# Cross-attention and frequency FFN on one core: statistics of the first norm for two tiles at once, and the query's bias through TensorE with both fp16 parts read from PSUM

## The chip, the cores and the metric

One NeuronCore of a Trainium2 chip runs the kernel. The metric is device time in microseconds of one execution. Before the change it was 755.85 us, the median of three runs (755.44 to 758.63).

## What is computed

Eight sequences of 1024 rows with 512 features (`x`), and for each sequence 64 context rows. The layer is cross-attention with 16 heads of 32 features, then a linear map that is written as a product in frequency space:

```python
x = x + attention(layernorm(x), ctx, ctx)        # q = n @ Wq.T + bq; k, v from ctx; softmax; @ Wo.T + bo
x = x + real(ifft(fft(layernorm(x)) @ W)) + bias # W = w_real + i w_imag
```

`layernorm` subtracts the row mean and divides by sqrt(variance + 1e-5). All inputs and the output are fp32.

## The kernel before

The 8192 rows are 64 tiles of 128 rows; a tile has its rows on the 128 partitions. The setup (about 100 us) turns the context into keys and values, the weights into scaled fp16 pairs, and the frequency map into one 512x512 matrix. Then all five engines run through the 64 tiles.

Matrix products keep fp32-like accuracy with fp16 operands: each operand is split into a high part (its fp16 value) and a low part (the remainder), and three products (high-high, high-low, low-high) are summed in PSUM (`PASSES`). So for each of the query, output and FFN products one tile takes 12 products of 128x128 with 512 columns. Values, scores (`ps_s`) and the sums of the values (`ps_o`) have smaller ones. An operand's parts are brought into the layout that TensorE wants by DMA transposes that SP issues.

The order on each engine is written out by hand. `staged((lag, stage), ...)` gives a step: in step k an engine runs each listed stage for tile k - lag, in the listed order, and `steps` repeats this, in a loop over the sequences but for the first and last. Each engine works in its own order and waits on semaphores; `due` is that wait. A stage with lag -2 is two tiles ahead of lag 0.

What a tile goes through, with the lines:
- VectorE takes mean and variance (`stat1`, L817; `moments1`, L821), GpSimd makes 1/sqrt (`deviation`, L402 and L405) and minus mean times it (`shift_of`, L415), ScalarE norms the row (`first_norm`, L549) and makes the high part (`n1_high`), GpSimd the low part (`n1_rest`, L383).
- TensorE multiplies with Wq (`queries`, L1040). VectorE scales the product and adds the bias, into SBUF (`take_q`, L799), ScalarE makes the high part (`q_high`), GpSimd the low part (`q_rest`, L383 with tile `q_parts`). One PSUM bank, `ps_q`, holds the product; TensorE waits for `q_kept` before it writes it again.
- TensorE makes the scores (L1027), VectorE the row maximum (`maximum`, L805) and the subtraction (`shift`, L811, tile `shifted`), ScalarE the exponential (`exponentials`, L575) and its high part (`p_high`, L581), VectorE the remainder (`p_rest`, L839). There is one buffer `shifted` and one `prob`.
- Values (L1053), the division by the sum (`reciprocals`, L825; `take_o`, L831), parts, output product (L1065), residual (L851), the second norm (L856, L860, L555), the FFN product (L1076) and the result (L789). GpSimd adds the two biases to the rows (L442, L430) beside this.

The orders around the change, ahead of it, are on ScalarE `first_norm`, `place_keys`, `exponentials`, `p_high`, `n1_high`, `second_norm`, `n2_high`, `o_high`, `q_high`; on VectorE `stat1`, `result`, `maximum`, `shift`, `reciprocals`, `take_q`, `take_o`, `o_rest`, `residual`, `moments1`, `p_rest`, `stat2`, `moments2`; on TensorE `scores`, `queries`, `values`, `project`, `forward`; on GpSimd `n2_rest`, `n1_rest`, `deviation2`, `add_bo`, `q_rest`, `add_bias`, `deviation1`.

## Time and profile before

| | |
|---|---|
| median of three runs | 755.85 us |
| profiled execution, its own time | 755.07 us |
| its span | 753.3 us |
| busy: TensorE, VectorE, ScalarE, GpSimd | 674.3, 617.7, 431.2, 608.0 us |
| mean granted TensorE clock | 0.986 |
| share of the DMA engines that SP's queue took | 97.7% |

Times in the rows are microseconds from the start of the span unless marked ns. PE is TensorE, DVE is VectorE, ACT is ScalarE, POOL is GpSimd, SPq is SP issuing DMAs. A row of a timeline gives the start, the duration, the instruction with output and inputs, and in brackets the idle time of its engine just before it and what ended it. Neighbours on one engine may overlap by up to 0.1 us. A busy TensorE is not TensorE at its peak, since products are pipelined.

### The profile page before, as it was taken

How to read it: one execution, taken by the hardware profiler on the slowest of the kernel's cores; microseconds unless marked ns; L12 is line 12 of the kernel's file. 1: busy time of each engine (PE TensorE's matmuls, PEld its weight loads, DVE VectorE, ACT ScalarE, POOL GpSimd, SP SyncE). 2: the span in 40 equal slices, each digit the busy share in tenths (PEclk: the TensorE clock that was granted, in tenths of full speed). 3: DMA queues.
4: the chain of work that ended last, by engine and by line, in shares of the span. 5: the costliest groups of instructions: out<-in, count | busy, mean ns of one | idle time of the engine just before them, and what ended most of it. 6: DMA issues, size and time to landing. Idle time of an engine off the chain costs nothing.

```text
span 753.3 us, 18810 instructions
## 1 busy us (share of the span) xinstructions
PE 674.3 (90%) x6332; PEld 361.0 (48%) x6332; DVE 617.7 (82%) x930; ACT 431.2 (57%) x581; POOL 608.0 (81%) x729
## 2 busy tenths in 40 slices
PE   5899766898989999999999999999999999999886
PEld 4788533444445444444444444444444444455432
DVE  2688659999998988888888888888888988889952
ACT  3453565656666665656566656565666666555521
POOL 3145788799998999999999999899989999995553
PEclk9999998999999999999999999999999999999998
DMA  9463599999999999999999999999999999999982
GB/s 274 176 167 114 105 173 174 194 185 215 217 202 219 211 211 213 210 214 216 215 209 214 207 205 213 209 211 218 213 212 208 203 210 217 185 199 190 176 168 84
DMA packets 427908, 147.91 MB, mean 196 GB/s; under 512 B 413792, under 2 KB 415456, under 8 KB 427744
## 3 DMA queue, kind: packets, MB, share of 16 engines
q1 hardware_dynamic: 427872, 147.44, 97.7%
q8 instruction: 21, 0.34, 0.2%
q14 instruction: 15, 0.12, 0.0%
HBM read 26.28 MB, written 16.78 MB: 57 GB/s over the span
## 4 chain that ended last, share of the span: by engine, by line
POOL 32%; PE 26%; issue 15%; DVE 11%; DMA 10%; ACT 3%; SPq 2%; POOLq 1%; DVEq 0%; ACTq 0%
POOL q_parts L383 8%; POOL n_parts L383 7%; PE ps_ffn L1076 7%; PE ps_proj L1065 7%; DMA n2T<-n_parts 7%; POOL rows L430 6%; PE ps_q L1040 6%; POOL rstd L405 4%; POOL vareps L402 2%; DVE most L805 2%; DMA oT<-o_parts 2%; PE ps_o L1053 2%; POOL rows L442 2%; PE ps_s L1027 1%; DVE shifted L811 1%
## 5 line engine op out<-in xcount | busy, mean ns | idle before, releaser
L1076 PE MATMUL ps_ffn<-ffn,n2T 128*128 128x512 f16 x768 | 178.4, 382 | 34.1 <-DMA n2T<-n_parts 33.2
L1040 PE MATMUL ps_q<-WqT,n1T 128*128 128x512 f16 x768 | 181.6, 387 | 2.4 <-DVE q_sum L799 2.4
L1065 PE MATMUL ps_proj<-WoT,oT 128*128 128x512 f16 x768 | 176.3, 379 | 8.2 <-DMA oT<-o_parts 8.2
L383 POOL TENSOR_TENSOR n_parts<-n,n_parts 128x512 f16<-128x512 f32 x128 | 149.7, 1187 | 16.9 <-ACT n_parts L474 15.8
L1076 PEld LDWEIGHTS ps_ffn<-ffn,n2T 128*128 128x128 f16 x768 | 71.1, 98 | 139.7 <-DMA n2T<-n_parts 48.0
L549 ACT ACTIVATE n<-rows,minus_mean,rstd 128x512 f32 (+1 forms) x64 | 52.0, 813 | 148.7 <-POOL minus_mean L415 148.6
L575 ACT ACTIVATE prob<-shifted,factors 128x1024 f32<-128x1024 f32 x64 | 73.4, 1148 | 85.9 <-DVE shifted L811 85.9
L383 POOL TENSOR_TENSOR q_parts<-q_sum,q_parts 128x512 f16<-128x512 f32 x64 | 119.0, 1860 | 0.0
L1040 PEld LDWEIGHTS ps_q<-WqT,n1T 128*128 128x128 f16 x768 | 71.1, 99 | 85.5 <-issue 9.6
L1065 PEld LDWEIGHTS ps_proj<-WoT,oT 128*128 128x128 f16 x768 | 70.6, 98 | 85.3 <-DMA oT<-o_parts 6.3
L839 DVE SCALAR_TENSOR_TENSOR prob_parts<-prob,prob_parts 128x1024 f16<-128x1024 f32 x64 | 89.3, 1395 | 3.0 <-ACT prob_parts L581 2.9
L405 POOL TENSOR_TENSOR rstd<-vareps,minus_half 128x1 f32<-128x1 f32 x128 | 72.4, 566 | 18.3 <-POOL vareps L402 3.1
L430 POOL TENSOR_TENSOR rows<-rows,bias_rows 128x512 f32 (+1 forms) x64 | 85.8, 1341 | 0.0
L789 DVE SCALAR_TENSOR_TENSOR rows<-ps_ffn,factors,rows 128x512 f32 (+1 forms) x64 | 47.8, 747 | 46.2 <-POOL rows L430 32.2
L474 ACT ACTIVATE n_parts<-n 128x512 f16<-128x512 f32 x128 | 79.6, 622 | 6.8 <-DMA n1T<-n_parts 4.1
L442 POOL TENSOR_TENSOR rows<-rows,bo_rows 128x512 f32 (+1 forms) x64 | 81.0, 1266 | 0.1
L811 DVE TENSOR_TENSOR shifted<-ps_s,most 128x1024 f32<-128x1024 f32 x64 | 78.4, 1225 | 2.7
L805 DVE TENSOR_REDUCE most<-ps_s 128x16 f32<-128x1024 f32 x64 | 77.7, 1214 | 2.6 <-PE ps_s L1027 2.6
L851 DVE SCALAR_TENSOR_TENSOR rows<-ps_proj,factors,rows 128x512 f32 (+1 forms) x64 | 48.0, 750 | 26.6 <-PE ps_proj L1065 26.3
L581 ACT ACTIVATE prob_parts<-prob 128x1024 f16<-128x1024 f32 x64 | 67.6, 1057 | 3.0
L415 POOL TENSOR_SCALAR minus_mean<-moments,rstd 128x1 f32<-128x1 f32 x128 | 47.3, 370 | 19.6 <-POOL rstd L405 16.4
L1053 PEld LDWEIGHTS ps_o<-value_blocks,probT 128*128 128x128 f16 x1536 | 55.0, 97 | 14.6 <-DMA probT<-prob_parts 0.3
(132 smaller groups left out, 841.3 us busy)
## 6 DMA issues: line engine op xcount, KB each, us to landing
rows<-in_x_dram SPq DMA_DIRECT2D x32, 512.0 KB, 4.3
out_dram<-rows SPq DMA_DIRECT2D x32, 512.0 KB, 3.6
key_stack<-ffn SPq DMA_DIRECT2D x12, 128.0 KB, 2.7
raw<-in_ctx_dram SPq DMA_DIRECT2D x1, 1024.0 KB, 6.2
raw<-in_L_xattn_Wk_dram SPq DMA_DIRECT2D x4, 256.0 KB, 7.6
raw<-in_L_xattn_Wv_dram SPq DMA_DIRECT2D x1, 1024.0 KB, 10.4
wide<-cos_sin_dram SPq DMA_DIRECT2D x1, 1024.0 KB, 12.6
raw<-n_L_ffn_w_freq_real_dram SPq DMA_DIRECT2D x2, 512.0 KB, 9.4
```

Source lines behind the costliest of these rows:

```text
L383: return pool.tensor_tensor(to, whole, high, ALU.subtract)
L405: pool.tensor_tensor(rstd[:, norm, slot], vareps[:, norm, slot], minus_half[:], ALU.pow).then_inc(done, 1)
L430: pool.tensor_tensor(row, row, bias_rows[:], ALU.add).then_inc(x2b_made, 1)
L442: pool.tensor_tensor(row, row, bo_rows[:], ALU.add).then_inc(xb_made, 1)
L474: return act.activation(to, whole, ACT.Copy)
L575: act.activation(prob[:], shifted[:].rearrange("p h n -> p (h n)"), ACT.Exp, scale=factors[:, SCORES:SCORES + 1]).then_inc(p_made, 1)
L805: dve.tensor_reduce(most[:, t % 2], scores, AX.X, ALU.max).then_inc(s_max, 1)
L811: dve.tensor_tensor(shifted[:], scores, most[:, t % 2].unsqueeze(2).to_broadcast([P, HEADS, KEYS]), ALU.subtract).then_inc(s_shifted, 1)
L839: dve.scalar_tensor_tensor(out=prob_parts[:, t % 2, LOW], in0=prob[:], scalar=2.0 ** P_GAIN, in1=prob_parts[:, t % 2, HIGH], op0=ALU.mult, ...
L1040: last = pe.matmul(ps_q[:], n1T[:, t % 2, left, c], WqT[:, right, :, c, :], start=(c == 0 and i == 0), stop=(c == C - 1 and i == 2))
L1065: last = pe.matmul(ps_proj[:], oT[:, t % 2, left, c], WoT[:, right, :, c, :], start=(c == 0 and i == 0), stop=(c == C - 1 and i == 2))
L1076: last = pe.matmul(ps_ffn[:], n2T[:, t % 2, left, c], ffn[:, right, c], start=(c == 0 and i == 0), stop=(c == C - 1 and i == 2))
```

## The change

Three things change.

1. The first norm's statistics. GpSimd's `deviation1` runs for odd tiles only and then handles two tiles with each instruction, on two columns: variance plus eps, minus mean, the power, and a product. VectorE's statistics (`stat1`, `moments1`) and this stage move one step earlier, to lag -7. The small tiles `moments`, `vareps`, `rstd` and `minus_mean` hold 8 tiles instead of 4.
2. The query's bias. In the setup the bias, scaled to the product's units, is split in two fp32r parts, one on the lower and one on the upper 64 partitions (`bq_parts`), and GpSimd builds a matrix with ones in row 0 and row 64 (`pick_rows`). TensorE starts each query sum with one more product of these two, 128x128 with 512 columns in fp32r. SP waits for `pick_rows` before it loads the output bias, whose tile GpSimd used for it.
3. The query's parts. `take_q` and its tile `q_sum` go. ScalarE's `q_high` reads `ps_q` with a scale, right behind `p_high` in its order instead of last. The low part moves from GpSimd to VectorE, where `take_q` stood: one `scalar_tensor_tensor` of `ps_q` and the high part. TensorE now waits for `q_lo` before it writes `ps_q` again. The columns of Wq and bq are given in another order, so that both read `ps_q` straight.

The loads of `x` wait in addition for the second `part_lo`. The diff, cut:

```diff
@@ SP
+            sp.wait_ge(rows_picked, 1)
             sp.dma_start(bo_rows[:], bo.partition_broadcast(P)).then_inc(rows_in, 16)
...
                         sp.wait_ge(cols_lo, 8)
+                        sp.wait_ge(part_lo, 2)
@@ GpSimd
+            pool.memset(bo_rows[:, :P], 0.0).then_inc(ones_row, 1)
+            pool.wait_ge(ones_row, 1)
+            for head in range(2):
+                pool.memset(bo_rows[head * KEYS:head * KEYS + 1, :P], 1.0).then_inc(ones_row, 1)
+            pool.wait_ge(ones_row, 3)
+            pool.tensor_copy(pick_rows[:], bo_rows[:, :P]).then_inc(rows_picked, 1)
...
             def deviation1(b, t):
-                deviation(b, t, x_moments, x_var_eps, x_rstd, 0)
-                shift_of(b, t, x_rstd, x_shift, 0)
+                if t % 2 == 1:
+                    both = slice(t % TPB - 1, t % TPB + 1)
+                    due(pool, (x_moments, at(b, t) + 1), alone=True)
+                    pool.tensor_scalar(vareps[:, 0, both], moments[:, 0, both, 1], EPS, 2.0 ** (-2 * LN_GAIN),
+                                       ALU.add, ALU.mult).then_inc(x_var_eps, 1)
+                    pool.tensor_scalar(minus_mean[:, 0, both], moments[:, 0, both, 0], -1.0, None,
+                                       ALU.mult).then_inc(x_var_eps, 1)
+                    due(pool, (x_var_eps, 2 * rounds(b, t) + 2), alone=True)
+                    pool.tensor_tensor(rstd[:, 0, both], vareps[:, 0, both], minus_half[:], ALU.pow).then_inc(x_rstd, 1)
+                    due(pool, (x_rstd, rounds(b, t) + 1), alone=True)
+                    pool.tensor_tensor(minus_mean[:, 0, both], minus_mean[:, 0, both], rstd[:, 0, both],
+                                       ALU.mult).then_inc(x_shift, 1)
...
-            def q_rest(b, t):
-                due(pool, (q_hi, at(b, t) + 1), alone=True)
-                parts_of = q_parts[:, t % 2].rearrange("p g u a d -> p a u g d")
-                rest(parts_of[:, LOW], q_sum[:, t % 2].rearrange("p (u g d) -> p u g d", u=2, d=HD),
-                     parts_of[:, HIGH]).then_inc(q_lo, 1)
-            step = staged((7, n2_rest), (-4, n1_rest), (6, deviation2), (-2, add_bo), (-1, q_rest), (7, add_bias),
-                          (-6, deviation1))
+            step = staged((7, n2_rest), (-4, n1_rest), (6, deviation2), (-2, add_bo), (7, add_bias),
+                          (-7, deviation1))
@@ ScalarE
             def first_norm(b, t):
-                due(act, (x_shift, at(b, t) + 1))
+                due(act, (x_shift, rounds(b, t) + 1))
...
             def q_high(b, t):
-                due(act, (q_kept, at(b, t) + 1))
+                due(act, (q_made, at(b, t) + 1))
                 due(act, (q_turned[t % 2], rounds(b, t) * 16))
...
-                high(q_parts[:, t % 2, :, :, HIGH].rearrange("p g u d -> p u g d"),
-                     q_sum[:, t % 2].rearrange("p (u g d) -> p u g d", u=2, d=HD)).then_inc(q_hi, 1)
+                act.activation(q_parts[:, t % 2, :, :, HIGH].rearrange("p g u d -> p (g u) d"),
+                               ps_q[:].rearrange("p (h d) -> p h d", d=HD), ACT.Identity, bias=0.0,
+                               scale=factors[:, QUERY:QUERY + 1]).then_inc(q_hi, 1)
-            step = staged((-5, first_norm), (-1, place_keys), (1, exponentials), (1, p_high), (-5, n1_high), (6, second_norm),
-                          (6, n2_high), (3, o_high), (-2, q_high))
+            step = staged((-5, first_norm), (-1, place_keys), (1, exponentials), (1, p_high), (-2, q_high), (-5, n1_high), (6, second_norm),
+                          (6, n2_high), (3, o_high))
@@ VectorE
-                dve.tensor_scalar(bq_rows[:], bq_rows[:], gains[:, 1, PB:PB + 1], None, ALU.mult).then_inc(query_ready, 1)
+                link(dve.tensor_scalar(bq_rows[:], bq_rows[:], gains[:, 1, PQ:PQ + 1], 2.0 ** LN_GAIN, ALU.mult, ALU.mult))
+                link(dve.tensor_copy(bq_parts[:], bq_rows[:]))
+                low = slice(P // 2, P)
+                dve.tensor_tensor(bq_parts[low], bq_rows[low], bq_parts[low].bitcast(F32), ALU.subtract).then_inc(query_ready, 1)
...
-                due(dve, (q_made, at(b, t) + 1))
-                due(dve, (q_lo, at(b, t) - 1))
-                dve.scalar_tensor_tensor(out=q_sum[:, t % 2], in0=ps_q[:], scalar=factors[:, QUERY:QUERY + 1], in1=bq_rows[:],
-                                         op0=ALU.mult, op1=ALU.add).then_inc(q_kept, 1)
+                due(dve, (q_hi, at(b, t) + 1))
+                parts_of = q_parts[:, t % 2].rearrange("p g u a d -> p a (g u) d")
+                dve.scalar_tensor_tensor(out=parts_of[:, LOW], in0=ps_q[:].rearrange("p (h d) -> p h d", d=HD),
+                                         scalar=factors[:, QUERY:QUERY + 1], in1=parts_of[:, HIGH],
+                                         op0=ALU.mult, op1=ALU.subtract).then_inc(q_lo, 1)
...
-            step = staged((-6, stat1), (8, result), (1, maximum), (1, shift), (3, reciprocals), (-2, take_q),
-                          (3, take_o), (4, o_rest), (5, residual), (-6, moments1), (1, p_rest), (5, stat2),
+            step = staged((-7, stat1), (8, result), (1, maximum), (1, shift), (3, reciprocals), (-2, q_rest),
+                          (3, take_o), (4, o_rest), (5, residual), (-7, moments1), (1, p_rest), (5, stat2),
                           (5, moments2))
...
             spread_values()
+            step(0, -7)
             step(0, -6)
             spectrum(7)
@@ TensorE, queries
+                    pe.wait_ge(rows_picked, 1)
+                    pe.wait_ge(query_ready, 3)
...
-                due(pe, (q_kept, at(b, t)))
+                due(pe, (q_lo, at(b, t)))
+                pe.matmul(ps_q[:], pick_rows[:], bq_parts[:], start=True, stop=False)
                 for c in range(C):
                     for i, (left, right) in enumerate(PASSES):
                         last = pe.matmul(ps_q[:], n1T[:, t % 2, left, c], WqT[:, right, :, c, :],
-                                         start=(c == 0 and i == 0), stop=(c == C - 1 and i == 2))
+                                         start=False, stop=(c == C - 1 and i == 2))
```

## Rows read from the trace of the kernel before

**Rows 1.** Page, part 4: the chain that ended last, shares by engine.

```profile
POOL 32%; PE 26%; issue 15%; DVE 11%; DMA 10%; ACT 3%; SPq 2%; POOLq 1%; DVEq 0%; ACTq 0%
```

**Rows 2.** Stretches on all engines, busy us (instructions), granted clock, DMA share, GB/s.

```profile
100.00:120.00 20.00, 13.28 (x188) 7.31 (x188) 15.72 (x18) 13.21 (x15) 16.53 (x16) 0.84 0.98 191
200.00:300.00 100.00, 94.47 (x926) 46.63 (x925) 89.40 (x133) 62.04 (x84) 91.30 (x109) 1.00 1.08 212
```

**Rows 3.** Timeline of GpSimd, 301 to 322 us: start, duration, instruction, idle before.

```profile
311.79 2.14 POOL L383 TENSOR_TENSOR q_parts<-q_sum,q_parts 128x512 f16<-128x512 f32 x1
...
315.25 0.19 POOL L402 TENSOR_SCALAR vareps<-moments 128x1 f32<-128x1 f32 x1
...
316.39 0.26 POOL L415 TENSOR_SCALAR minus_mean<-moments,rstd 128x1 f32<-128x1 f32 x1 [0.17 <-POOL rstd L405]
```

**Rows 4.** Timeline of VectorE: a shift, then one tile, and a later remainder.

```profile
317.45 1.23 DVE L811 TENSOR_TENSOR shifted<-ps_s,most 128x1024 f32<-128x1024 f32 x1
...
396.88 1.23 DVE L811 TENSOR_TENSOR shifted<-ps_s,most 128x1024 f32<-128x1024 f32 x1
...
398.18 0.66 DVE L799 SCALAR_TENSOR_TENSOR q_sum<-ps_q,factors,bq_rows 128x512 f32<-128x512 f32 x1
...
400.23 0.75 DVE L851 SCALAR_TENSOR_TENSOR rows<-ps_proj,factors,rows 128x512 f32 x1 [0.19 <-PE ps_proj L1065]
...
400.99 1.49 DVE L839 SCALAR_TENSOR_TENSOR prob_parts<-prob,prob_parts 128x1024 f16<-128x1024 f32 x1
...
404.95 0.75 DVE L789 SCALAR_TENSOR_TENSOR rows<-ps_ffn,factors,rows 128x512 f32 x1 [0.93 <-POOL rows L430]
...
406.86 1.23 DVE L811 TENSOR_TENSOR shifted<-ps_s,most 128x1024 f32<-128x1024 f32 x1
...
450.85 1.19 DVE L839 SCALAR_TENSOR_TENSOR prob_parts<-prob,prob_parts 128x1024 f16<-128x1024 f32 x1
```

**Rows 5.** Groups by line and shape, 200 to 600 us: busy, mean ns, idle.

```profile
L839 DVE SCALAR_TENSOR_TENSOR prob_parts<-prob,prob_parts 128x1024 f16<-128x1024 f32 x41 | 56.2, 1371 | 0.0
...
L817 DVE BATCH_NORM_STATS2 stats<-rows 128x6 f32 x40 | 27.8, 694 | 4.9 <-issue 4.0
```

**Rows 6.** Timeline of ScalarE, 301 to 322 us.

```profile
318.79 1.15 ACT L575 ACTIVATE prob<-shifted,factors 128x1024 f32<-128x1024 f32 x1 [0.99 <-DVE shifted L811]
320.05 1.06 ACT L581 ACTIVATE prob_parts<-prob 128x1024 f16<-128x1024 f32 x1
321.01 0.61 ACT L474 ACTIVATE n_parts<-n 128x512 f16<-128x512 f32 x1
```

**Rows 7.** Groups by line and shape, 20 to 60 us.

```profile
L956 PE MATMUL ps_q<-turned 128*128 128x512 f32 x12 | 2.9, 389 | 0.0
...
L517 ACT ACTIVATE keys<-ps_q,bk_cols 128x512 f32<-128x512 f32 x2 | 1.4, 690 | 1.5 <-PE ps_q L956 1.5
```

**Rows 8.** Timeline of TensorE: query products at two clocks.

```profile
120.06 4.65 PE L1040 MATMUL ps_q<-WqT,n1T 128*128 128x512 f16 x12
...
156.08 2.76 PE L1040 MATMUL ps_q<-WqT,n1T 128*128 128x512 f16 x12
```

**Rows 9.** Timeline of VectorE: the shifts of tiles 0, 7, 61 and 62.

```profile
102.36 1.23 DVE L811 TENSOR_TENSOR shifted<-ps_s,most 128x1024 f32<-128x1024 f32 x1
...
158.75 1.23 DVE L811 TENSOR_TENSOR shifted<-ps_s,most 128x1024 f32<-128x1024 f32 x1
...
691.95 1.22 DVE L811 TENSOR_TENSOR shifted<-ps_s,most 128x1024 f32<-128x1024 f32 x1
...
699.33 1.22 DVE L811 TENSOR_TENSOR shifted<-ps_s,most 128x1024 f32<-128x1024 f32 x1
```

**Rows 10.** Timelines of the setup: VectorE, SP's queue, TensorE.

```profile
57.42 3.33 DVE L701 SCALAR_TENSOR_TENSOR parts<-raw,gains,parts 128x2048 f16<-128x2048 f32 x1
...
63.20 1.31 SPq L333 DMA_DIRECT2D rows<-in_x_dram  x3
...
100.02 1.04 PE L1027 MATMUL ps_s<-batch_keys,qT 64*128 64x64 f16 x32 [4.11 <-DMA qT<-q_parts]
```

More of the change, by code:

```diff
@@ L396, in spectrum_rest, with deviation2 @@
                      spectra[:, n % 2, HIGH, n // 2].bitcast(F32)).then_inc(g_lo, 1)
-            def deviation(b, t, moments_made, sum_made, done, norm):
-                slot = slice(t % 4, t % 4 + 1)
-                due(pool, (moments_made, at(b, t) + 1), alone=True)
-                pool.tensor_scalar(vareps[:, norm, slot], moments[:, norm, t % 4, 1:2], EPS, 2.0 ** (-2 * LN_GAIN),
-                                   ALU.add, ALU.mult).then_inc(sum_made, 1)
-                due(pool, (sum_made, at(b, t) + 1), alone=True)
-                pool.tensor_tensor(rstd[:, norm, slot], vareps[:, norm, slot], minus_half[:], ALU.pow).then_inc(done, 1)
+            def deviation2(b, t):
+                slot = slice(t % TPB, t % TPB + 1)
+                due(pool, (x2_moments, at(b, t) + 1), alone=True)
+                pool.tensor_scalar(vareps[:, 1, slot], moments[:, 1, slot, 1], EPS, 2.0 ** (-2 * LN_GAIN),
+                                   ALU.add, ALU.mult).then_inc(x2_var_eps, 1)
+                due(pool, (x2_var_eps, at(b, t) + 1), alone=True)
+                pool.tensor_tensor(rstd[:, 1, slot], vareps[:, 1, slot], minus_half[:, 0:1], ALU.pow).then_inc(x2_rstd, 1)
+                due(pool, (x2_rstd, at(b, t) + 1), alone=True)
+                pool.tensor_scalar(minus_mean[:, 1, slot], moments[:, 1, slot, 0], rstd[:, 1, slot], -1.0,
+                                   ALU.mult, ALU.mult).then_inc(x2_shift, 1)
             def n2_rest(b, t):
@@ L409, in n2_rest @@
                 rest(n2_parts[:, t % 2, LOW], n2[:, t % 2], n2_parts[:, t % 2, HIGH]).then_inc(n2_lo, 1)
-            def shift_of(b, t, deviation_made, done, norm):
-                slot = slice(t % 4, t % 4 + 1)
-                due(pool, (deviation_made, at(b, t) + 1), alone=True)
-                pool.tensor_scalar(minus_mean[:, norm, slot], moments[:, norm, t % 4, 0:1], rstd[:, norm, slot], -1.0,
-                                   ALU.mult, ALU.mult).then_inc(done, 1)
-            def deviation1(b, t):
-                deviation(b, t, x_moments, x_var_eps, x_rstd, 0)
-                shift_of(b, t, x_rstd, x_shift, 0)
-            def deviation2(b, t):
-                deviation(b, t, x2_moments, x2_var_eps, x2_rstd, 1)
-                shift_of(b, t, x2_rstd, x2_shift, 1)
+            def deviation1(b, t):
+                if t % 2 == 1:
[10 more added lines that the diff above has]
+                                       ALU.mult).then_inc(x_shift, 1)
             def add_bias(b, t):
@@ L790, in result, with q_rest @@
                                          op0=ALU.mult, op1=ALU.add).then_inc(y_made, 1)
-            def take_q(b, t):
+            def q_rest(b, t):
                 if t == 0 and isinstance(b, int):
@@ L1119, in given @@
         args.append(nc.dram_tensor(name, a.shape, _mybir.dt.from_np(a.dtype), kind="ExternalInput").ap())
+    by_half = _np.arange(inputs["L0_xattn_bq"].size).reshape(2, 8, -1).transpose(1, 0, 2).ravel()
     for name in _INS:
-        given(f"in_{name}_dram", _np.ascontiguousarray(inputs[name]))
+        laid = inputs[name][by_half] if name in ("L0_xattn_Wq", "L0_xattn_bq") else inputs[name]
+        given(f"in_{name}_dram", _np.ascontiguousarray(laid))
     width = inputs["x"].shape[-1]
```

30 lines of the change are left out of this document (16 added, 14 removed).

## The prediction

> **What bounds the kernel now.** I read the page first: its chain of waits gives GpSimd the largest share and TensorE the next [rows 1]. Then the stretches: from 200 us on VectorE, GpSimd and TensorE are each busy for 89 to 94 of 100 us [rows 2], so no share alone names the bound, and any engine that is made to wait two or three microseconds per tile becomes it. Then one tile in order of time. GpSimd goes round almost without a gap: the query's remainder takes 2.14 us, one norm's deviation and shift 1.40 us (315.25 to 316.65) [rows 3]. VectorE's only long waits in a round are 0.93 us for GpSimd's bias sum and 0.19 us for TensorE [rows 4]. ScalarE does the exponential the moment VectorE's shift is done, then the high part of the probabilities, then the first norm's high part, each directly behind the last [rows 6]. The shifts of tiles 7 and 61 start 533.2 us apart: 54 intervals of 9.87 us [rows 9]. GpSimd sets them.
>
> **What the change takes away.** On GpSimd the query's remainder goes: 2.1 us per tile [rows 3]. Of two first-norm deviations (1.4 us each) one set stays for two tiles, about 0.6 us per tile less. GpSimd's round would be 9.87 - 2.1 - 0.6 = 7.2 us, far from the bound. If nothing else moved, TensorE would come next: busy 94.5 of 100 us is 9.3 us per tile, and the bias product adds one fp32r product, 0.24 us by 2.9 us for 12 (0.39 us if its whole length showed) [rows 2, 7]: 9.6 to 9.7 us.
>
> **What it adds: a ring of waits between VectorE and ScalarE.** This decides. Before, VectorE took the query from PSUM right behind the reciprocals, 1.30 us after the shift's start [rows 4]; it needed only TensorE, which had finished. Now VectorE's piece at that place is the low part, and it waits for ScalarE's high part of the same tile. On ScalarE that stands behind the exponential and the high part of the probabilities of the same step, and the exponential waits for the very shift that VectorE has just made. Both engines take their work in order. So in each step: shift(t) on VectorE, exponential(t), p_high(t), q_high(t+3) on ScalarE, q_rest(t+3) on VectorE, and behind it everything else of VectorE's step until shift(t+1). No buffer lets either engine slip past the other; a ring has to close once per tile. Its length:
> - shift start to exponential start, when ScalarE waits: 317.45 to 318.79 in the trace, 1.34 us (the exponential's row shows that it waited for the shift) [rows 4, 6];
> - exponential to p_high 1.26 us, p_high to the next ScalarE piece 0.96 us [rows 6];
> - q_high: 0.69 us is what a 128x512 read of PSUM with a per-partition bias took [rows 7], 0.61 us a high part out of SBUF [rows 6]; I take 0.66 us, and 0.06 us for the semaphore. Together q_rest starts 4.3 us after the shift, instead of 1.3 us;
> - q_rest to the next shift: from the query's taking to the next shift 8.68 us passed (398.18 to 406.86) [rows 4]. Off that come the waits, 0.19 and 0.93 us, with 0.17 us of overlap between neighbours that they had hidden: 7.4 us. The remainder of the probabilities in it took 1.49 us there; it takes 1.19 us at best and 1.37 us on average [rows 4, 5], so 7.1 to 7.4 us. First-norm statistics that start late with no releaser ("issue") cost 4.0 us over 40 tiles, 0.1 us each [rows 5]. The new piece reads PSUM and writes 512 fp16 elements, where the old one wrote 512 fp32 in 0.66 us; the like shape per element (1.19 us for 1024) says no more, 0 to 0.1 us. I take 7.3 us.
>
> Ring: 4.3 + 7.3 = 11.6 us per tile, between 11.3 and 12.0, against 9.87 us.
>
> The Trainium skill, SBUF — State Buffer, section Who interferes with whom, says that a VectorE instruction with two SBUF inputs shares a read interface with GpSimd, and one with at most one SBUF input does not. The spread of 1.19 to 1.49 us for one shape fits it. By that rule alone, with GpSimd idle over a third of the time, the probabilities' remainder would always run at its best; the ring would be 11.3 us and the kernel 845 us. By the mean row it is 11.6 us. I keep the mean, as GpSimd's n2 and n1 remainders fall just beside it in every second step.
>
> **What lies beside the ring.** TensorE needs 9.6 us and gets 11.6. The bias product is hidden with 2 us to spare. The query's PSUM is now held until q_rest, and TensorE writes it again only in its next step. Scores of that tile come three steps later. GpSimd's pair of statistics waits for VectorE's second tile; ScalarE needs it behind about 6.7 us of its own work counted from the shift, and it lies ready at about 8.3 us, so ScalarE's first norm waits about 1.6 us, ends 3 us before the next shift (2 us where it also places keys), and costs nothing. SP's load of a pair of tiles used to start two steps ahead of their statistics and now starts one ahead; that is 11 us for a landing of 4.3 us (median on the page).
>
> **Ends.** Setup: one more statistics piece, 0.69 us, and its aggregation stand on VectorE ahead of the last spectrum: 0.8 us on the chain [rows 5]. The loads' new wait is for a piece that ends at 60.7 us, before the first load at 63.2 us: nothing [rows 10]. The bias takes three VectorE pieces instead of one, 0 to 1 us more (twice the 0.5 us that a piece of 512 elements a lane takes), in front of a wait for ScalarE that hides most: 0.2 us. SP's new wait for GpSimd's row pattern (GpSimd has nothing else from 7 to 25 us) and the pattern's few small pieces: nothing. First shift +1 us. Scores of tile 0 waited for the query's transpose, not for the query [rows 10], and still do. From shift 0 to shift 7 the ring is not yet full: 7.9, 10.2 (the FFN matrix's remainder is in it), 8.5, 9.1, 10.5, 10.5, 11.3 us, built from the same spacings. The first is 4.3 for the way to q_rest, and 0.6, 0.1, 1.1, 0.6 and 1.2 for q_rest, an aggregation, the remainder, a statistics piece and the maximum; the output's two pieces add 0.6 each as they start, the residual with the second statistics 1.4, the result 0.7. That is 68.0 us against 56.4 us [rows 9], +11.6 us. Shifts 7 to 61: 54 x (11.6 - 9.87) = +93.4 us. After tile 61 no query is left, and the intervals were already VectorE's own, 7.4 us [rows 9]: 0.
>
> Sum, against the profiled execution's own 755.07 us (span 753.3 us, and 0.8 us under the runs' median): 755.1 + 1 + 11.6 + 93.4 = 861 us.
>
> **Rivals.**
> - *GpSimd's relief counts, faster.* It holds if q_high can be done ahead of the exponential's wait, so that the low part never waits; then TensorE's 9.65 us is the interval and 61 x 0.22 = 13 us are won: 742 us. For it: GpSimd heads the chain [rows 1]. Against: the order on ScalarE in the diff. It decides from the point where q_rest starts under 2.6 us after the shift.
> - *It comes out even:* the ring closes, but VectorE's pieces behind it start so promptly that 4.3 + 5.6 us suffice. It needs 1.7 us less VectorE work than any row shows: 755 us.
> - *TensorE's clock falls and TensorE sets the time.* With 2 us idle in each step. In 100 to 120 us, where it was busy 13.3 of 20 us, the granted clock was 0.84, and twelve query products took 4.65 us instead of 2.76 [rows 2, 8]; 1.2 and 2.4 GHz are its levels. 9.6 / 0.84 = 11.4 us still fits the ring; from a mean of 0.83 down it decides. At 0.80 the step is 12.0 us: 755 + 12.6 + 54 x 2.13 = 883 us; at 0.75 it is 12.8 us and 926 us. The Trainium skill, TensorE: Matmul & The Clock Gate, section A second HAM failure mode, says that frequent small idle stretches between groups of products can make the clock swing; in 200 to 300 us here it stayed at 1.00 with idle of about 0.6 us per tile. I keep it as a rival of small weight.
>
> **Chances.** The ring at 11.3 to 12.0 us: 0.84, 845 to 883 us. TensorE's clock: 0.05, 883 to 926 us. A kernel slower by half of that, since some wait that I put on the ring overlaps: 0.04, near 755 + 53 = 808 us. Even: 0.02. Faster: 0.05. Time 861 us, range 838 to 890 us. A measurement of this kernel tells 0.5% from no change: faster 0.05, within 0.02, slower 0.93.
>
> **What would show it.** In the changed kernel's steady stretch: an idle of about 2.7 us in front of VectorE's new PSUM piece, ended by ScalarE's query part; shifts 11.6 us apart; GpSimd busy near 56% (9.1 us per tile less 2.1 and 0.5, of 11.6) and VectorE near 75%; ScalarE's query part directly behind p_high, 3.6 us after the shift's start; TensorE idle about 2 us per step. The forecast is wrong if shifts come under 11 us apart, if that idle is under 2 us, or if the clock in the steady stretch is under 0.85.

## The result, and the profile after

The changed kernel takes 884.04 us (median of four runs, 882.12 to 885.75) against 756.75 us of the kernel before beside it: a ratio of 1.168, 95% interval 1.164 to 1.172. The profiled execution took 882.12 us, its span 880.3 us; that is 127.0 us over the span before. Forecast were 861 us and 838 to 890. Every ratio in this document is of undisturbed executions alone: one of the four with nineteen added instructions (775.05 us) counts as disturbed, so it is in that run's median but not in its ratio.

The page of the changed kernel, in its parts: busy time, queue of the instruction fetches, the chain that ended last by engine, and two groups with their idle time and its releaser.

```profile
span 880.3 us, 18689 instructions
...
PE 723.0 (82%) x6396; PEld 382.7 (43%) x6396; DVE 617.3 (70%) x932; ACT 433.5 (49%) x581; POOL 496.3 (56%) x605
...
q1 hardware_dynamic: 427872, 147.44, 83.6%
q8 instruction: 66, 1.08, 0.5%
...
DVE 40%; issue 23%; ACT 13%; PE 12%; DMA 6%; POOL 3%; DVEq 2%; ACTq 1%; SPq 1%; POOLq 0%
...
L810 DVE SCALAR_TENSOR_TENSOR q_parts<-ps_q,factors,q_parts 128x512 f16<-128x512 f32 x64 | 47.8, 747 | 163.0 <-ACT q_parts L597 162.9
...
L851 DVE SCALAR_TENSOR_TENSOR prob_parts<-prob,prob_parts 128x1024 f16<-128x1024 f32 x64 | 90.3, 1411 | 0.2 <-ACT prob_parts L588 0.2
```

The chain that was GpSimd's [rows 1] is now VectorE's, and the new line L810, the query's low part, stands with 163 us of idle in front of it, all of it for ScalarE's high part. One line has no counterpart in anything that I forecast: 66 packets of instructions, where the page before has 21.

The same tile on two engines, VectorE first, then ScalarE (start, duration, instruction, idle before it and its releaser).

```profile
394.99 1.23 DVE L823 TENSOR_TENSOR shifted<-ps_s,most 128x1024 f32<-128x1024 f32 x1
396.13 0.25 DVE L837 RECIPROCAL per_sum<-ps_o 128x16 f32<-128x16 f32 x1
399.09 0.75 DVE L810 SCALAR_TENSOR_TENSOR q_parts<-ps_q,factors,q_parts 128x512 f16<-128x512 f32 x1 [2.72 <-ACT q_parts L597]
...
400.95 0.74 DVE L863 SCALAR_TENSOR_TENSOR rows<-ps_proj,factors,rows 128x512 f32 x1
...
401.70 1.19 DVE L851 SCALAR_TENSOR_TENSOR prob_parts<-prob,prob_parts 128x1024 f16<-128x1024 f32 x1
402.81 0.69 DVE L868 BATCH_NORM_STATS2 stats<-rows 128x6 f32 x1
...
404.49 0.73 DVE L800 SCALAR_TENSOR_TENSOR rows<-ps_ffn,factors,rows 128x512 f32 x1
405.14 1.22 DVE L817 TENSOR_REDUCE most<-ps_s 128x16 f32<-128x1024 f32 x1
406.38 1.23 DVE L823 TENSOR_TENSOR shifted<-ps_s,most 128x1024 f32<-128x1024 f32 x1
...
413.11 1.62 DVE L851 SCALAR_TENSOR_TENSOR prob_parts<-prob,prob_parts 128x1024 f16<-128x1024 f32 x1
```

```profile
396.25 1.15 ACT L582 ACTIVATE prob<-shifted,factors 128x1024 f32<-128x1024 f32 x1 [5.78 <-DVE shifted L823]
397.42 1.06 ACT L588 ACTIVATE prob_parts<-prob 128x1024 f16<-128x1024 f32 x1
398.39 0.67 ACT L597 ACTIVATE q_parts<-ps_q,factors 128x512 f16<-128x512 f32 x1
...
404.66 0.81 ACT L556 ACTIVATE n<-rows,minus_mean,rstd 128x512 f32 x1 [3.20 <-POOL minus_mean L436]
```

Here the ring is to be read off: shift at 394.99, exponential at 396.25, p_high at 397.42, q_high at 398.39, q_rest at 399.09 after 2.72 us of nothing, the next shift at 406.38. q_rest stands 4.10 us behind the shift where the query was taken 1.30 us behind it [rows 4]. In the regular stretches the intervals go 11.40, 11.70, 11.40, 11.70: 11.55 us, against 9.87. Which of the two it is goes mostly by the remainder L851: 1.19 us in this step and 1.62 us in the next (at 413.11 us). GpSimd's own remainders run beside it in every second step only:

```profile
401.95 1.00 POOL L429 TENSOR_SCALAR vareps<-moments 128x2 f32<-128x2 f32 x1 [5.42 <-DVE moments L833]
...
412.50 3.25 POOL L393 TENSOR_TENSOR n_parts<-n,n_parts 128x512 f16<-128x512 f32 x2 [1.92 <-ACT n_parts L481]
```

Where 127.0 us lie, by the starts of the shifts (in the order first shift, 0 to 7, 7 to 61, 61 to the end of the span; the columns of the variants are used below):

| kernel | first shift | 0 to 7 | 7 to 61 | rest | span |
|---|---|---|---|---|---|
| before | 102.36 | 56.39 | 533.20 | 61.3 | 753.3 |
| forecast | +1 | +11.6 | +93.4 | 0 | +106 |
| changed | +4.83 | +13.3 | +105.9 | +3.0 | +127.0 |
| changed, padded | +5.9 | +13.3 | +92.0 | +1.0 | +112.2 |
| q_rest late, padded | +5.7 | +10.4 | -16.4 | -0.8 | -1.2 |
| q_high first, padded | +5.8 | +5.1 | -14.9 | +3.0 | -1.1 |
| statistics alone | +3.1 | +0.2 | -12.0 | +1.5 | -7.2 |
| before, placed as the changed | -0.1 | -0.2 | +41.9 | +1.2 | +42.9 |

Between tiles 7 and 61 the mean interval is 639.1 / 54 = 11.84 us, not 11.55. Nearly all of the difference sits at five places, one per turn of the loop (a turn covers eight tiles; in the padded kernel below, where these five places are quiet, the mean is 11.58 us), where two long intervals follow each other, such as 15.48 and 13.31, or 14.33 and 12.49. TensorE's timeline at the turn near 270 us, and its waits of that kind in front of the scores between 200 and 700 us (in total, times, longest; PEld is its loading of weights):

```profile
266.65 0.26 PE L1040 MATMUL ps_s<-batch_keys,qT 64*128 64x64 f16 x6 [2.61 <-issue]
270.27 0.87 PE L1040 MATMUL ps_s<-batch_keys,qT 64*128 64x64 f16 x26 [3.35 <-issue]
...
271.67 4.22 PE L1056 MATMUL ps_q<-WqT,n1T 128*128 128x512 f16 x12
...
PEld ps_s L1040 <- issue: 44.8, 47, 3.7
...
PE ps_s L1040 <- issue: 24.8, 10, 3.6
```

Thirty-two small products of one tile's scores are cut in two, with 2.61 and 3.35 us ahead of the parts in which TensorE waited for nothing that a semaphore shows. The starts of the 66 fetches say what for: in the kernel before none falls between 220.7 and 630.7 us, in the changed kernel nine fall into each of five turns, and 66 less 21 is 5 times 9. TensorE fetches its loop's instructions again each time round.

The Trainium skill, Runtime: NRT & Kernel Launch, section Instruction fetch mechanics, says that instructions come in blocks of 256, that TensorE's instruction memory holds 2048, and that a taken branch whose target is outside the current window of two blocks has to wait until the target is fetched. The packets agree in size (1.08 MB in 66 is 16 KB each), and the place agrees, the turn. The window of two does not: by it both kernels would fetch at every turn, and the one before doesn't. The changed loop has 1574 TensorE instructions, the one before 1558; both are under 2048, so by number alone neither had to be fetched again. What decides became the subject of half of the runs.

### The profile page after: what moved, and what is told of

The parts are those of the page before. It is cut to its first block, busy times and chain, and to the rows that moved or that the text cites. A ratio compares the mean times of both kernels' runs of the same rounds, so it can differ in the third digit from the quotient of the medians.

```text
span 880.3 us, 18689 instructions
## 1 busy us (share of the span) xinstructions
PE 723.0 (82%) x6396; PEld 382.7 (43%) x6396; DVE 617.3 (70%) x932; ACT 433.5 (49%) x581; POOL 496.3 (56%) x605
## 3 DMA queue, kind: packets, MB, share of 16 engines
q8 instruction: 66, 1.08, 0.5%
## 4 chain that ended last, share of the span: by engine, by line
DVE 40%; issue 23%; ACT 13%; PE 12%; DMA 6%; POOL 3%; DVEq 2%; ACTq 1%; SPq 1%; POOLq 0%
DVE shifted L823 8%; ACT prob L582 7%; DVE most L817 7%; ACT q_parts L597 4%; DVE stats L868 4%; DVE rows L863 4%; DVE o_rows L843 4%; DVE o_parts L680 4%; DVE rows L800 3%; PE ps_ffn L1092 3%; DMA n2T<-n_parts 3%; PE ps_proj L1081 2%; PE ps_q L1056 2%; DVE prob_parts L851 2%; DMA oT<-o_parts 2%
## 5 line engine op out<-in xcount | busy, mean ns | idle before, releaser
L1092 PE MATMUL ps_ffn<-ffn,n2T 128*128 128x512 f16 x768 | 187.4, 396 | 65.1 <-DMA n2T<-n_parts 64.0
L393 POOL TENSOR_TENSOR n_parts<-n,n_parts 128x512 f16<-128x512 f32 x128 | 173.9, 1376 | 89.2 <-ACT n_parts L481 89.2
L1056 PE MATMUL ps_q<-WqT,n1T 128*128 128x512 f16 x768 | 189.2, 399 | 0.0
L810 DVE SCALAR_TENSOR_TENSOR q_parts<-ps_q,factors,q_parts 128x512 f16<-128x512 f32 x64 | 47.8, 747 | 163.0 <-ACT q_parts L597 162.9
L1092 PEld LDWEIGHTS ps_ffn<-ffn,n2T 128*128 128x128 f16 x768 | 73.7, 101 | 174.5 <-DMA n2T<-n_parts 81.4
L429 POOL TENSOR_SCALAR vareps<-moments 128x2 f32<-128x2 f32 x32 | 29.1, 909 | 186.4 <-DVE moments L833 186.3
L556 ACT ACTIVATE n<-rows,minus_mean,rstd 128x512 f32 (+1 forms) x64 | 51.6, 806 | 99.8 <-POOL minus_mean L436 99.8
L851 DVE SCALAR_TENSOR_TENSOR prob_parts<-prob,prob_parts 128x1024 f16<-128x1024 f32 x64 | 90.3, 1411 | 0.2 <-ACT prob_parts L588 0.2
L443 POOL TENSOR_TENSOR rows<-rows,bias_rows 128x512 f32 (+1 forms) x64 | 81.3, 1270 | 0.0
L1040 PE MATMUL ps_s<-batch_keys,qT 64*128 64x64 f16 x2048 | 43.6, 194 | 30.6 <-issue 24.8
L1040 PEld LDWEIGHTS ps_s<-batch_keys,qT 64*128 64x128 f16 x2048 | 35.3, 97 | 59.5 <-issue 55.1
L562 ACT ACTIVATE n<-rows,minus_mean,rstd 128x512 f32 (+1 forms) x64 | 51.4, 802 | 17.6 <-POOL minus_mean L417 17.6
```

What stands on the lines that cost most here:

```text
L393: return pool.tensor_tensor(to, whole, high, ALU.subtract)
L443: pool.tensor_tensor(row, row, bias_rows[:], ALU.add).then_inc(x2b_made, 1)
L851: dve.scalar_tensor_tensor(out=prob_parts[:, t % 2, LOW], in0=prob[:], scalar=2.0 ** P_GAIN, in1=prob_parts[:, t % 2, HIGH], op0=ALU.mult, ...
L1040: last = pe.matmul(ps_s[:, half, KEYS * g:KEYS * g + KEYS], qT[of_head, t % 2, g], batch_keys[of_head, t // 4 % 2, kind, g], start=(kind = ...
L1056: last = pe.matmul(ps_q[:], n1T[:, t % 2, left, c], WqT[:, right, :, c, :], start=False, stop=(c == C - 1 and i == 2))
L1092: last = pe.matmul(ps_ffn[:], n2T[:, t % 2, left, c], ffn[:, right, c], start=(c == 0 and i == 0), stop=(c == C - 1 and i == 2))
```

## The experiments

Two theories were tested, each against rivals. Theory of the ring: the 11.55 us are the closed chain shift, exponential, p_high, q_high, q_rest, and the rest of VectorE's step. Rivals: the bias product on TensorE, TensorE's clock. Theory of the fetches: the excess at the turns comes from where TensorE's loop lies in its program, and not from what it does. Positions and lengths below are counted in TensorE's compiled instructions; the padding is increments of a semaphore that nothing waits for.

**q_high ahead of the exponentials.**

```diff
-            step = staged((-5, first_norm), (-1, place_keys), (1, exponentials), (1, p_high), (-2, q_high), ...
+            step = staged((-5, first_norm), (-1, place_keys), (-2, q_high), (1, exponentials), (1, p_high), ...
```

> The changed kernel with one move: ScalarE takes the query's high part ahead of the exponential instead of behind p_high. Ring theory: VectorE's wait of 2.72 us in front of its low part goes, the regular interval falls from 11.55 us to TensorE's own 9.6 to 9.7 us, and with the stalls of TensorE's instruction fetch left in (some 20 to 30 us in all) the kernel takes 765 to 785 us. Rival, TensorE's work or clock sets the time: the interval stays near 11.5 us, 870 us or more. Rival, VectorE's new piece itself is the cost: 0.1 us per tile at most would be saved.

Measured 811.01 us, ratio 1.076 (1.072 to 1.079). The ring is cut, and the interval falls to about 9.95 us, yet the time misses the range by far, and 66 fetches with long turns (15.48 and 12.88 us, 14.31 and 11.98) stayed. The waits of ScalarE between 200 and 600 us:

```profile
ACT q_parts L597 <- DMA qT<-q_parts: 94.8, 32, 4.8
...
ACT q_parts L597 <- PE ps_q L1056: 48.1, 4, 13.2
```

q_high now waits for the transfer that transposes the query two tiles earlier out of the same buffer. Whether that or the fetches held the time stayed open until the same order ran with padding, below.

**The bias product left out** (the query's bias is missing from the computation).

```diff
-                pe.matmul(ps_q[:], pick_rows[:], bq_parts[:], start=True, stop=False)
```

> The changed kernel without the bias product on TensorE (the query's bias is left out of the computation), all else as it is. Theory that the eight added products in TensorE's loop body make it fetch its instructions again at each turn of the loop: the 16 KB fetches fall from 66 to about 21, the long intervals at the turns (12 to 15.5 us) become 11.6 to 12, and the kernel takes 860 to 866 us instead of 884; the regular interval stays 11.55 us. Rival, the product's own time counts: the regular interval falls by 0.24 us and the turns stay, 868 us by another way. Rival, the turns' stalls are the ring's: nothing changes there, 880 us or more.

Measured 863.08 us, ratio 1.144 (1.141 to 1.148). The regular intervals stay at 11.40 and 11.70 us to the hundredth. The saving lies elsewhere: 21 fetches instead of 66, and turns of 12.35 and 11.75 us, 14.0 us less between tiles 7 and 61 (5.4 us more are saved behind tile 61, and why was not followed). Against the padded kernel, which keeps the product and fetches as little, shifts 7 to 61 take the same: 625.16 and 625.18 us. So the product costs nothing there, and two instructions less per tile in TensorE's program (the product and its weight load: 1558 again, from 1965) removed the refetching.

**The changed kernel, padded.** Nothing of the work changes; the loop stands 60 instructions later.

```diff
+            for _ in range(60):
+                pe.sem_inc(pad, 1)
             pe.wait_ge(ident_in, 16)
```

> The changed kernel with 60 semaphore increments put at the head of TensorE's program, where it waits for its first data anyway. The loop body keeps its 1574 instructions of 64 bytes but starts at instruction 2045 instead of 1985. Theory A, the number of 16 KB blocks that the loop body touches decides: from 2045 it touches one block fewer, the fetches fall to about 21 and the kernel takes 860 to 866 us. Theory B, the length of the body decides: 66 fetches and 884 us stay.

Measured 868.07 us, ratio 1.150 (1.148 to 1.153): 16 us less than the changed kernel, from sixty instructions more. The page shows 22 fetches, and the waits of TensorE's products for "issue" at the scores are gone from its list. The table above puts 13.9 of 14.8 us of span between tiles 7 and 61. This run also answers the rival of TensorE's clock. Here is the stretch from 240 to 740 us (busy time of TensorE, its weight loads, VectorE, ScalarE, GpSimd, then granted clock, DMA share, GB/s):

```profile
240.00:740.00 500.00, 420.52 (x3996) 207.47 (x3994) 372.38 (x559) 262.38 (x354) 313.09 (x386) 1.00 0.85 180
```

With the clock at its upper level throughout, the intervals are still 11.40 and 11.70 us.

**q_rest behind p_rest on VectorE, padded as well.** One entry of VectorE's order moves.

```diff
-            step = staged(..., (3, reciprocals), (-2, q_rest), (3, take_o), ..., (1, p_rest), (5, stat2), ...
+            step = staged(..., (3, reciprocals), (3, take_o), ..., (1, p_rest), (-2, q_rest), (5, stat2), ...
```

> The changed kernel with the padding of the run before (60 increments) and with VectorE's low part of the query moved behind the remainder of the probabilities; ScalarE's order stays. Ring theory: the high part is ready about 4.2 us after the shift and VectorE comes for it at about 5.2 us, so nothing waits; the interval is TensorE's, 9.6 to 9.7 us, or a little more where the loads come late (VectorE's own round is 8.7 us), and the kernel takes 745 to 765 us. Rival, the change costs more than the ring (clock, PSUM held long, late loads): 800 us or more, as with the high part ahead of the exponential (811 us).

Measured 754.19 us, ratio 0.9995 (0.997 to 1.002). VectorE's timeline of one tile, and the stretches of all engines:

```profile
302.40 1.22 DVE L824 TENSOR_TENSOR shifted<-ps_s,most 128x1024 f32<-128x1024 f32 x1
...
305.70 0.75 DVE L864 SCALAR_TENSOR_TENSOR rows<-ps_proj,factors,rows 128x512 f32 x1 [0.59 <-PE ps_proj L1084]
...
306.46 1.19 DVE L852 SCALAR_TENSOR_TENSOR prob_parts<-prob,prob_parts 128x1024 f16<-128x1024 f32 x1
307.57 0.75 DVE L811 SCALAR_TENSOR_TENSOR q_parts<-ps_q,factors,q_parts 128x512 f16<-128x512 f32 x1
...
311.66 1.22 DVE L824 TENSOR_TENSOR shifted<-ps_s,most 128x1024 f32<-128x1024 f32 x1
...
300.00:400.00 100.00, 99.77 (x974) 51.14 (x972) 94.36 (x137) 63.65 (x85) 74.02 (x97) 1.00 1.06 220
400.00:500.00 100.00, 100.00 (x983) 51.10 (x982) 93.02 (x138) 65.45 (x90) 72.94 (x92) 1.00 1.06 221
```

q_rest starts 5.2 us behind the shift and waits for nothing; the work stays the same, and 113 us of span against the padded kernel are gone, all of its 112 over the kernel before. TensorE is busy for all of 100 us: it is the bound, at 9.5 us per tile (308.01 to 317.53 us, scores to scores), of which the bias product takes 0.34 to 0.35 us from its start to the next product's.

**The same move without the padding.**

> The changed kernel with VectorE's piece q_rest moved behind p_rest, and without the padding at the head of TensorE's program; it leaves nothing out. With the padding the same order took 754 us. Theory of the ring: the move alone takes the ring away, so the regular interval is about 9.5 us, bounded by TensorE; theory of blocks: the loop stands where the changed kernel's does, so some 60 to 70 fetches and 3 to 5 us lost at each of five turns: 770 to 780 us. Rival: the padding did nothing of its own here, 754 us; or the move alone does not help and the time stays above 840 us.

Measured 811.93 us, ratio 1.076 (1.072 to 1.079). The sign is as expected, the size isn't: the sixty idle instructions are worth 57.7 us here, not 16 to 26, with 66 fetches and turns of 15.43 and 13.70 us.

**q_high first, padded.**

> The changed kernel with ScalarE's q_high ahead of the exponentials, as in the run that took 811 us, and with the sixty increments at the head of TensorE's program, so that its loop reaches into 7 blocks. It leaves nothing out. Theory of blocks: 22 fetches, turns like the rest, 811 less 15 to 20 us: 790 to 797 us; the regular interval stays near 9.95 us, which is what q_high's wait for the query's transposing transfer leaves. Rival: the long turns of that run belong to the new order itself and stay: 808 to 812 us.

Measured 753.57 us, ratio 0.997 (0.995 to 0.999), under the range. The fetches alone had made 57.4 us of the 811, and the interval falls with them from 9.95 us to about 9.6. My reading that the wait for the query's transfer set that interval has fallen: q_high waits for it here too (115.6 us over 42 tiles between 200 and 600 us), and costs nothing, as TensorE is the bound.

**The kernel before, moved by 37 and by 19 instructions.** Is it only the place?

```diff
+            for _ in range(37):        # and 19 in the other run
+                pe.sem_inc(pad, 1)
```

> The kernel before with 37 semaphore increments at the head of TensorE's program, so that its loop body, still 1558 instructions, ends at instruction 3559, where the changed kernel's ends. Theory A, position decides whether TensorE's instructions stay: 16 KB fetches rise from 21 to 60 to 70, the turns of the loop stall TensorE by some 6 us, and the kernel takes 775 to 790 us. Theory B, the body's length decides: 21 fetches and 755 us.

With 37: 757.95 us, ratio 1.003 (1.001 to 1.006), 21 fetches: no effect. The expectation had looked at the loop's end alone. Counted in blocks that the loop reaches into, with an offset that is worked out in the last section, 37 leave it at 7, as the start moves out of its block too; a count of 8 is had with 19.

> The kernel before, with nineteen increments of an unused semaphore at the head of TensorE's program, so that its loop (1558 instructions) stands 19 instructions later than in the kernel before and 18 earlier than in the run with 37. It leaves nothing out. Theory of blocks: whether TensorE fetches its instructions again in every turn of the loop goes by how many blocks of 256 instructions the loop reaches into. By the positions of the programs so far it is 7 for the kernel before, for the run with 37 and for every padded kernel of the changed loop, and 8 only for the changed kernel and for the one with q_high first. With 19 the end has passed into a further block and the start hasn't left the first: 8. So about 60 to 70 fetches of instructions in the profile where the kernel before has 21, intervals at the turns of the loop 2 to 5 us longer than the rest, and 770 to 785 us. Rival: only the changed loop's length of 1574 instructions with its place matters, or the earlier gain of the padding came from something else: then 755 to 758 us, 21 fetches, and turns like the rest (10.1 us).

With 19: 767.55 us (757.56 to 775.05), ratio 1.010 (1.003 to 1.017), 30 fetches: under the range and far from 60 fetches. TensorE's timeline at the one turn that fetched, and the page's line of the queue:

```profile
319.14 0.39 PE L1030 MATMUL ps_s<-batch_keys,qT 64*128 64x64 f16 x7 [3.61 <-issue]
323.30 0.87 PE L1030 MATMUL ps_s<-batch_keys,qT 64*128 64x64 f16 x25 [3.77 <-issue]
324.10 5.07 PE L1043 MATMUL ps_q<-WqT,n1T 128*128 128x512 f16 x12
...
q8 instruction: 30, 0.49, 0.3%
```

The turn shows the same stall, 3.61 and 3.77 us, in a kernel that has nothing of the change; its two intervals are 16.70 and 12.47 us, 9.4 us over two regular ones of 9.87. The other four turns are clean. So the count of blocks says where it can happen; it doesn't say that it happens each time. Of the other executions one took 757.6 us, as if no turn had fetched, and one 766.6 us, as if one had; only the profiled one (768.5 us) shows it.

**The kernel before, placed as the changed kernel.** Two increments at the head and two in each tile's queries bring its loop to 1985 to 3559, exactly where the changed kernel's stands.

```diff
+                pe.sem_inc(pad, 1)
+                pe.sem_inc(pad, 1)
                 due(pe, (n1_turned[t % 2], rounds(b, t) * 16 + 16))
```

> The kernel before, nothing of the change in it, with two increments of an unused semaphore at the head of TensorE's program and two more in the queries' piece of each tile, so that its loop of 1574 instructions stands at the very place, 1985 to 3559, where the changed kernel's stands. It leaves nothing out. The run with nineteen increments fetched again at one turn of five only, so the count of blocks alone is not the whole rule; this run asks whether place and length of TensorE's program are all that is needed, whatever the kernel. Theory of the place: 60 to 70 fetches of instructions, every turn of the loop about 9 us longer (what the one refetching turn of that run cost), 755 plus 5 times 9 = 795 to 810 us. Rival: the changed kernel refetches for something else in it (its order, its timing, VectorE's shorter program), and this run shows 21 to 30 fetches and 755 to 768 us.

Measured 797.81 us, ratio 1.055 (1.052 to 1.059): within what was expected. Its timeline of TensorE at a turn, stretches around it, and the page's line:

```profile
238.94 0.27 PE L1030 MATMUL ps_s<-batch_keys,qT 64*128 64x64 f16 x6 [1.85 <-issue]
242.96 0.87 PE L1030 MATMUL ps_s<-batch_keys,qT 64*128 64x64 f16 x26 [3.76 <-issue]
243.77 5.20 PE L1045 MATMUL ps_q<-WqT,n1T 128*128 128x512 f16 x12
...
239.00:243.00 4.00, 0.24 (x8) 0.12 (x10) 0.00 (x0) 0.15 (x1) 3.54 (x6) 0.86 1.28 142
243.00:249.00 6.00, 6.00 (x45) 2.67 (x46) 2.45 (x2) 2.32 (x3) 2.61 (x3) 0.52 1.24 240
249.00:260.00 11.00, 11.00 (x121) 5.87 (x118) 9.39 (x16) 4.55 (x7) 5.66 (x9) 1.00 0.59 97
...
q8 instruction: 66, 1.08, 0.6%
```

66 fetches, nine in each of five turns, and 42 us, from instructions that do nothing. The stall is 1.85 and 3.76 us; behind it the granted clock is 0.52, near the lower of its two levels, in a stretch in which TensorE was busy throughout, and the twelve query products take 5.20 instead of 2.76 us. It is back at 1.00 in the next stretch. So one turn costs 41.9 / 5 = 8.4 us, about 5.6 of it waiting and 2.4 slow products.

**The statistics alone.** The kernel before with the pairs of deviations and the earlier statistics, nothing of the bias.

> The kernel before with only the statistics part of the change (one GpSimd set for two tiles, a step earlier); the query's path is the old one. Theory that GpSimd set the old interval: its round falls by 0.5 to 0.6 us from 9.87 to about 9.3 us, TensorE is next with 9.35 to 9.45 us, and the kernel takes 728 to 740 us, with 1 us more in the setup. Rival, TensorE or the DMA transposes were the bound already: 750 to 757 us.

Measured 748.46 us, ratio 0.991 (0.988 to 0.994): faster than both kernels, and still 8 us above the expected range. GpSimd's busy time falls by about 0.4 us per tile (359 of 400 us busy at 9.65 us each, 365 at 9.87 before), the interval to 9.65 us, and the next bounds are close: TensorE is busy for 387 of 400 us. Two waits between 200 and 600 us:

```profile
DVE stats L820 <- DMA rows<-in_x_dram: 24.6, 17, 2.7
...
PE ps_ffn L1080 <- DMA n2T<-n_parts: 11.7, 27, 1.1
```

The first is for the loads of x, which now have one step less.

**Loads one step earlier,** with the statistics alone and with q_rest late.

```diff
-            step = staged((-8, load), (8, store), ...
+            step = staged((-8, load_first), (-9, load_early), (8, store), ...
```

> The statistics part alone, and SP issues three of four loads of x one step earlier. In the statistics-only kernel VectorE waited 24.6 us in 200 to 600 us for loads. Theory, these waits set the rest of its interval: the interval falls from 9.65 to about 9.4 us (TensorE's), 735 to 742 us. Rival, TensorE and the transposes set it and the waits move elsewhere: 746 to 750 us.

> The late low part with padding, and the loads one step earlier as well. If loads held up VectorE there, 5 to 10 us less than without; if TensorE's 9.65 us is the bound, the same time within 3 us.

Measured 752.57 us, ratio 0.996 (0.994 to 0.998), and 762.96 us, ratio 1.009 (1.006 to 1.011). Both miss: shifts 7 to 61 lie 9.69 us apart in the first, no closer than without it (9.65), and VectorE's waits move to TensorE's projection (11.0 us between 200 and 600 us, and 22.0 in the second). An idle that was seen in front of the statistics was not what set the time. Why the second loses 9 us was not followed further.

## Why the prediction was right, and where it wasn't

- *The ring.* Right in mechanism and size. Forecast 4.3 us to q_rest and 7.3 behind it, 11.6 us; measured 4.10 (3.40 to q_high, forecast 3.6) and 7.29 or 7.6 us, 11.55 us. Moving q_rest alone takes all of the 112 us away that the padded kernel was over the one before; so it is shown. The idle that was to be about 2.7 us is 2.72 us. TensorE was to be idle for about 2 us per step; in the padded kernel it is for 79.5 us in 500, 1.8 us per step. VectorE is busy for 72% and GpSimd for 60% of the stretch from 200 to 600 us, forecast 75 and 56.
- *Shifts 7 to 61.* +105.9 against +93.4. The ring gives 92.0 (the padded run). The step that was missing altogether from the forecast: a change of TensorE's program moves and lengthens its loop, and this one made it fetch its instructions again at every turn. 13.9 us, shown by the padded run and by the kernel before in the same place.
- *0 to 7.* +13.3 against +11.6: the intervals built one by one (7.9, 10.2, 8.5, 9.1, 10.5, 10.5, 11.3) came as 8.73, 10.08, 8.67, 9.02, 10.78, 10.47 and 11.96 us. The first misses by 0.8 us, the last by 0.7.
- *The first shift.* +4.8 against +1. The bias pieces on VectorE were put at 0.2 us and cost 0.4: from the first of them to the next splitting 1.83 us pass (38.67 to 40.50), where it was 1.40 us (37.88 to 39.28). The splitting of [rows 10] starts 1.2 us later (58.64 against 57.42 us), but 0.8 us of that are there ahead of the bias pieces, and that start varies as much without them: the peaks of `keys`, ahead of the bias pieces, start at 32.65 to 33.91 us in the changed kernels without padding. The pair of statistics then adds 0.8 us as said (the last spectrum at 77.51 instead of 75.49 us). And "scores of tile 0 waited for the query's transpose and still do" was true and not enough: q_high of tile 2 waits for that same transfer, VectorE's q_rest for q_high, and the first maximum stands behind it. The rows are VectorE's and ScalarE's of the setup:

```profile
103.47 0.75 DVE L810 SCALAR_TENSOR_TENSOR q_parts<-ps_q,factors,q_parts 128x512 f16<-128x512 f32 x1 [5.65 <-ACT q_parts L597]
...
105.95 1.21 DVE L817 TENSOR_REDUCE most<-ps_s 128x16 f32<-128x1024 f32 x1
107.19 1.22 DVE L823 TENSOR_TENSOR shifted<-ps_s,most 128x1024 f32<-128x1024 f32 x1
...
102.75 0.69 ACT L597 ACTIVATE q_parts<-ps_q,factors 128x512 f16<-128x512 f32 x1 [5.15 <-DMA qT<-q_parts]
```

  Tile 0's scores end at 103.35 us (102.71 and 0.64); in the kernel before the maximum began where they ended (101.10 us, scores from 100.02 for 1.04 [rows 10]), and here it begins at 105.95, 2.6 us later. Of this I had seen the wait and not what had moved in behind it.

  The query's new path is only one of two causes. With the statistics alone, which leave the query as it was, the first maximum also comes 2.4 us behind its scores (101.86 and 104.23 us), as the statistics in front of it wait for a load of x:

```profile
103.61 0.70 DVE L820 BATCH_NORM_STATS2 stats<-rows 128x6 f32<-128x512 f32 x1 [5.05 <-DMA rows<-in_x_dram]
```

  That load was issued at 99.23 us there and at 99.75 us in the changed kernel. With the same 4.4 us the maximum could not have begun before about 104.7 us, an estimate; so about 1.4 of the 2.6 us would have been lost in any case, and the statistics' earlier place costs more at the start than the 0.8 us that I gave it. My 11 us between a load and its statistics hold for the steady steps and not for the first tile.
- *After tile 61.* +3.0 against 0; with the padding 2.0 of them are gone. The cause of the rest is open.
- *Beside the ring.* ScalarE's first norm was to wait 1.6 us and to end 3 us before the next shift. In every second step it waits 3.20 us and ends 0.9 us before it (404.66 and 0.81 us, shift at 406.38). This cost nothing, as forecast, but with 2 us less to spare.
- *Remainder of the probabilities.* It averages 1.40 us (33 pieces from 200 to 600 us), above the 1.37 us of before [rows 5], though GpSimd is busy for 60% of that stretch instead of 91%. Seventeen of them ran beside GpSimd's `vareps` alone and took 1.19 us, sixteen beside its remainders L393 and took 1.63 us. So it goes by what runs just beside it, not by the share. The GpSimd piece pays too: all 28 `vareps` of two columns that started beside a remainder took 1.00 to 1.07 us and ended 0.05 us behind its end; the four that ran without one took 0.19 us. By the reading that the prediction made of the Trainium skill, SBUF — State Buffer, section Who interferes with whom, the remainder would have run at 1.19 us throughout. The trace agrees that the two engines hinder each other, with the numbers above; a share of idle time does not tell when, and keeping the mean was right.
- *TensorE's clock.* From 200 us on it stayed at 0.93 to 0.97 in stretches of 100 us, over the 0.83 from which it would have decided. Part of the loss lies behind the stalls of the turns: 0.62 from 270 to 276 us, 1.00 again from 276 to 286 us. Part lies in regular steps, behind an idle of 2 to 3 us for a transfer:

```profile
409.92 4.14 PE L1092 MATMUL ps_ffn<-ffn,n2T 128*128 128x512 f16 x12 [2.65 <-DMA n2T<-n_parts]
...
411.00:415.00 4.00, 4.00 (x41) 1.80 (x39) 4.00 (x7) 2.53 (x4) 2.50 (x2) 0.57 0.82 226
```

  These twelve products took 4.14 us instead of 2.76, and the interval was 11.70 us as ever: the ring hides it. The padded kernel kept 1.00 with the same interval, so the clock did not set it. In the kernel of before, placed the same way, the slow products are part of 42 us.
- *Faster by GpSimd's relief.* In the padded run with q_high first, the relief gives 14.9 us between tiles 7 and 61, and the start of the kernel takes 10.9 of them and the end 3.0. 742 us had left that out.

The time came within 3% because the ring, the large term, was right. The misses are small beside it, and they all point one way: the setup's 3.8 us, 1.7 us to tile 7, 12.5 us from there to tile 61 and 3.0 us behind it add up to the 21 us between the forecast and the profiled run.

## What to carry to other kernels

When a piece moves to another engine, follow the in-order queues of both: if its new input stands behind something that waits for the first engine, a ring closes, and its length, added up from start to start, is the new interval, however idle every engine is. Place the consumer in the order where its input is already there; here one entry moved was worth 114 us. And after any edit of a looped program compare the count of instruction packets on the page: if it jumps, move the loop before judging the edit, since each of two edits that broke the ring read 811 us or 754 us by the place of the loop alone.

## What the hardware showed that I had not expected

- Instruction fetches at the turn of a loop: 49 instructions more in TensorE's program, which do nothing and of which 16 lie in its loop, cost 42 us (66 packets against 21), 8.4 us a turn, and 60 that do nothing won 57 us. With 2 us of idle per tile in the ring, the same refetching cost only 16 us.
- The rule behind it is open. All that refetched at every turn had loops of 1574 instructions at 1985 to 3559. What did not: 1558 at 1964, 2001 and 1965, and 1574 at 2045. The one at 1983 to 3541 refetched at one turn of five. Blocks of 256 that the loop reaches into, 8 against 7, sort these places if the program is loaded 47 to 60 instructions into a block, which no run measured; they don't explain the one in five. Two numbers point further and prove nothing: a turn fetches nine blocks and not eight, as if the block behind the loop were read too, and by that offset the loop of the one in five reaches only 4 to 17 instructions into its last block, the others 22 to 35.
- A stall of 5.6 to 7.4 us, in two parts, costs again behind itself: twelve query products took 4.22 to 5.20 us instead of 2.76, at a granted clock of 0.52 to 0.62.
